# Backward loops of a gated delta-rule layer: one half's decayed state is added by TensorE, the other half runs half a step behind

### What is the reference?

```python
def step(S, inp):
    qt, kt, vt, at, gft = inp          # at = kt * gamma, gamma = -sigmoid(x @ Wg)
    bs1 = jnp.einsum('bhk,bhkv->bhv', kt, S)
    S1 = S + at[..., :, None] * bs1[..., None, :]
    S2 = jnp.exp(gft)[..., None] * S1
    bs2 = jnp.einsum('bhk,bhkv->bhv', kt, S2)
    S3 = S2 + at[..., :, None] * bs2[..., None, :] + kt[..., :, None] * vt[..., None, :]
    o = jnp.einsum('bhk,bhkv->bhv', qt, S3)
    return (S3, o)
...
out = jnp.stack([z, z, o], axis=2).reshape(B, 3 * N, H, HD)[:, -N:]   # two of three tokens are zero
...
x = x + attn(layernorm(x)); x = x + ffn(layernorm(x))                 # ffn: top-1 of 16 experts, and a shared one
```

### What does the change do?

VectorE's `next_state` for half 1 is left out, except in the steps that write to SBUF (steps 21 and 32). In its place TensorE multiplies the decayed plane of half 1 by the identity, in two quadrants, and accumulates it onto the y term that is already in the PSUM bank. TensorE issues that in the middle of its front work: the items ahead of it are those whose estimated cost sums to at most 1.6 us. Half 0 runs half a step behind half 1: on every engine its step i - 1 is worked off beside half 1's step i. The reciprocals of the norms (`rk_of`) move on VectorE from the end of a step to behind half 1's three-plane product. At the border of the two runs ScalarE's restart of both halves and its copy of the sums move accordingly.

```diff
--- before.py
+++ after.py
@@ -915,8 +915,6 @@
                         k_norm(n)
                     if kind == "rk" and n >= EARLY:
                         evict(kind, n, rks[:, 0:wide_of(n)], cols=wide_of(n))
-                        if i == L1 - 1:
-                            begin_again(0)
                     if kind == "c" and n >= EARLY:
                         evict(kind, n, yk_at[:, 0:wide_of(n)], cols=wide_of(n))
                     if kind == "ffn_w" and n == 0:
@@ -1062,22 +1060,29 @@
                 S.activation(ch_t[q % 2], ch_m[r][:, :, at:at + PIECE, :].rearrange("p j c i -> p c i j"), ACT.Copy
                              ).then_inc(s_cp, 1)
 
+            def copy_u(h, i):
+
+                act.wait_ge(s_uterm[h], i + 1)
+                act.wait_ge(s_bp[h], i + 1)
+                S.activation(ucopy[:, h], bank[2 * h + 1], ACT.Copy).then_inc(s_uc[h], 1)
+
             for i in range(NT):
                 for kind, n in uses(i):
                     if kind == "rk":
                         spread_rk(n)
-                for h in (1, 0):
-
-                    act.wait_ge(s_uterm[h], i + 1)
-                    act.wait_ge(s_bp[h], i + 1)
-                    S.activation(ucopy[:, h], bank[2 * h + 1], ACT.Copy).then_inc(s_uc[h], 1)
                 if i == L1:
+                    begin_again(1)
+                if i:
+                    copy_u(0, i - 1)
+                if i == L1:
+                    begin_again(0)
+                if i == L1 + 1:
                     copy_sums(b_out.rearrange("p (a b) -> p a b", a=2))
+                copy_u(1, i)
                 if i == PIECE_AT:
                     piece(0)
-                if i == L1 - 1:
-                    begin_again(1)
                 front(i)
+            copy_u(0, NT - 1)
             S.activation(warm[:, 2:3], eps[:], ACT.Silu)
             copy_sums(ucopy)
             for h in (0, 1):
@@ -1331,18 +1336,20 @@
 
             for i in range(1, NT + 1):
                 coming = 2 if i + 2 == NEED[2] else None
+                if i > 1:
+                    add_u_term(0, i - 2)
                 if i == NEED[2]:
                     p_of(2)
                 add_u_term(1, i - 1)
                 if coming is not None:
                     gate_keys(coming)
-                add_u_term(0, i - 1)
                 if i == NEED[1]:
                     p_of(1)
                 if coming is not None:
                     y_of(coming)
-                for h in (1, 0):
-                    v_times_u(h, i - 1)
+                if i > 1:
+                    v_times_u(0, i - 2)
+                v_times_u(1, i - 1)
                 if coming is not None:
                     y_keys(coming)
                 for n in range(EARLY, NG):
@@ -1361,6 +1368,8 @@
                     G.memset(early[:, late0:late0 + OTHERS.n * D], 0.0).then_inc(s_rowz, 1)
                 if i in (23, 27, NT - 1):
                     route_part((23, 27, NT - 1).index(i))
+            add_u_term(0, NT - 1)
+            v_times_u(0, NT - 1)
             first = NT + 2
 
             SCATTER_AT = [j + 2 if j < 4 else SHARED_EVERY * (j // 4) + j % 4 + 1 for j in range(OTHERS.n)]
@@ -1678,8 +1687,6 @@
                     if kind == "c" and n < EARLY:
                         c_keys(n)
                 for kind, n in uses(i - 1):
-                    if kind == "squares":
-                        rk_of(n)
                     if kind == "rk" and n < EARLY:
                         keys(n)
                 if i == 2:
@@ -1772,7 +1779,7 @@
                     dve.wait_ge(s_mout, 16)
                 if i in (L1, NT):
                     next_state(h, i - 1, state[:, h])
-                else:
+                elif h == 0:
                     next_state(h, i - 1, bank[2 * h])
 
             def step(h, i):
@@ -1785,19 +1792,25 @@
             centre_router()
             keys(1)
             c_keys(0)
+            u_term(1, 0)
+            y_term(1, 0)
             step(0, 0)
+            c_keys(1)
             for i in range(1, NT + 1):
-                u_term(1, i - 1)
-                y_term(1, i - 1)
+                move_on(1, i)
+                if i not in (L1, NT):
+                    step(1, i)
+                for kind, n in uses(i - 1):
+                    if kind == "squares":
+                        rk_of(n)
                 u_term(0, i - 1)
-                if i == 1:
-                    c_keys(1)
-                move_on(1, i)
                 y_term(0, i - 1)
                 if i == L1:
+                    step(1, i)
                     move_on(0, i)
                 if i < NT:
-                    step(1, i)
+                    u_term(1, i)
+                    y_term(1, i)
                 if i != L1:
                     move_on(0, i)
                 if i < NT:
@@ -2123,9 +2136,13 @@
                 pe.wait_ge(s_rv, 3)
                 filled("te", n, T.matmul(port("te", n)[0:1, 0:P], fb[OTHERS.name]["r_tf"], c["ident"], start=True, stop=True))
 
-            def front(i):
-
-                for kind, n in uses(i):
+            COST = dict.fromkeys(("K", "V", "Q", "F", "G", "c", "gate"), 0.86)
+            COST.update(xT=0.6, xaT=0.6, rowsT=0.6, xmT=0.6, squares=1.04, rk=1.05, ffn_w=0.6, logits=0.5, xmL=0.5,
+                        totals=0.6, ranks=0.6, te=0.2, woT=0.15, woR=0.1, woC=0.3)
+
+            def front(items):
+
+                for kind, n in items:
                     if kind == "te":
                         tile_experts(n)
                     if kind == "xT":
@@ -2297,12 +2314,29 @@
                                    stop=i + 1 in (L1, NT), tile_position=(r.start, to))
                 ins.then_inc(s_ba[h], 1)
 
+            def add_decayed(i):
+
+                pe.wait_ge(s_term[1], i)
+                pe.wait_ge(s_add[1], i)
+                for r in QUADS:
+                    ins = T.matmul(bank[2][r], c["ident"][r, r], decayed[r, 1], start=False, stop=True,
+                                   tile_position=(r.start, r.start), skip_group_check=True)
+                ins.then_inc(s_state[1], 1)
+
             for i in range(NT):
-                for h in (1, 0):
-                    sums(h, i)
+                if i:
+                    sums(0, i - 1)
+                sums(1, i)
                 if not i:
                     head_sum(1)
-                front(i)
+                work_now = uses(i)
+                first = next((k for k in range(len(work_now)) if sum(COST[w] for w, _ in work_now[:k + 1]) > 1.6),
+                             len(work_now))
+                front(work_now[:first])
+                if i + 1 not in (L1, NT):
+                    add_decayed(i + 1)
+                front(work_now[first:])
+            sums(0, NT - 1)
             for h in (1, 0):
                 add_sum(h, NT - 1)
             for b in (6, 7):
```

### What did one profiled run look like?

How to read it: one execution, slowest core, us unless ns; L and a number is a source line. 1 busy time by engine, 2 the same in 40 slices (tenths; PEclk the granted TensorE clock), 3 DMA queues, 4 the chain that set the end, 5 groups by cost and what they waited for, 6 DMA issues and landing times.

```text
span 557.4 us, 8082 instructions
## 1 busy us (share of the span) xinstructions
PE 470.6 (84%) x2372; PEld 228.6 (41%) x2372; DVE 469.9 (84%) x810; ACT 269.7 (48%) x566; POOL 384.5 (69%) x391
## 2 busy tenths in 40 slices
PE   7888768888888868679588889889999999978992
PEld 6633323333343322133145546554554435643441
DVE  4989999999999999999878899749999989844751
ACT  4567754455555545432254446553545542842440
POOL 3288797979797879873778633445777676767554
PEclk9799999999999998998799999999999999999997
DMA  6921114930000289000071112330010000124350
GB/s 167 213 70 33 25 47 125 302 89 1 2 0 2 80 240 321 2 0 2 0 217 44 45 46 67 105 81 24 29 30 28 20 0 8 52 84 142 103 137 19
DMA packets 40383, 41.85 MB, mean 75 GB/s; under 512 B 4537, under 2 KB 33591, under 8 KB 39961
## 3 DMA queue, kind: packets, MB, share of 16 engines
q1 hardware_dynamic: 36404, 34.82, 23.1%
q0 software_dynamic: 2896, 6.09, 3.6%
q10 hardware_dynamic: 1040, 0.43, 0.3%
HBM read 23.87 MB, written 17.99 MB: 75 GB/s over the span
## 4 chain that ended last, share of the span: by engine, by line
PE 35%; DVE 32%; POOL 13%; issue 13%; ACT 5%; DMA 2%; POOLq 0%; SPq 0%; DVEq 0%; ACTq 0%
DVE grown L1733 10%; POOL grown L1330 8%; DVE ps L1767 6%; PE ps L2336 5%; PE ps L2339 3%; PE ps L2361 3%; DVE grown L1755 3%; PE ps L2350 2%; PE ps L2256 2%; PE ps L2412 2%; DVE ps L1761 2%; PE ps L2240 2%; PE ps L2415 2%; PE ps L2413 2%; PE ps L2241 2%
## 5 line engine op out<-in xcount | busy, mean ns | idle before, releaser
L1733 DVE TENSOR_TENSOR grown<-ps,steps 128x1536 f32<-128x1536 f32 x64 | 112.0, 1752 | 1.5
L1330 POOL TENSOR_TENSOR grown<-grown 128x512 f32<-128x512 f32 x64 | 80.7, 1268 | 41.0 <-DVE grown L1755 40.9
L2277 PE MATMUL ps<-grown,cst 64*64 64x512 f32 x256 | 72.2, 642 | 40.4 <-DVE grown L1733 40.0
L1073 ACT ACTIVATE uv<-ps 128x512 f32<-128x512 f32 x64 | 38.2, 597 | 92.2 <-DVE grown L1755 90.6
L2296 PE MATMUL ps<-uv,cst 64*64 64x512 f32 x256 | 72.7, 647 | 2.3 <-POOL uv L1209 2.3
L2283 PE MATMUL ps<-grown,cst 64*64 64x512 f32 x256 | 68.5, 613 | 0.0
L1209 POOL TENSOR_TENSOR uv<-uv,steps 128x512 f32<-128x512 f32 x64 | 67.5, 1076 | 0.0
L1418 POOL TENSOR_TENSOR early<-state,qT 128x512 f32<-128x512 f32 x22 | 37.9, 1724 | 30.9 <-DVE state L1747 30.9
L2277 PEld LDWEIGHTS ps<-grown,cst 64*64 64x64 f32 x256 | 13.6, 137 | 82.6 <-DVE grown L1733 80.1
L1767 DVE TENSOR_TENSOR ps<-ps,grown 128x512 f32<-128x512 f32 x60 | 41.6, 694 | 6.1 <-POOL grown L1330 6.1
L1755 DVE TENSOR_TENSOR grown<-ps,steps 128x512 f32<-128x512 f32 x64 | 43.4, 678 | 2.2 <-PE ps L2277 2.1
(11 more groups left out here) (270 smaller groups left out, 1109.6 us busy)
## 6 DMA issues: line engine op xcount, KB each, us to landing
steps<-gate_up_proj SPq DMA_DIRECT2D x1, 4096.0 KB, 15.5
slot_rows<-no_row SPq DMA_DIRECT2D x1, 2570.0 KB, 13.3
xs_others<-zeros SPq DMA_DIRECT2D x1, 2496.0 KB, 10.8
steps<-xs_others SPq DMA_DIRECT2D x19, 128.0 KB, 2.2
ys_others<-e_y SPq DMA_DIRECT2D x19, 128.0 KB, 1.8
steps<-slot_rows SPq DMA_DIRECT2D x9, 257.0 KB, 3.1
early<-chain_m SPq DMA_DIRECT2D x4, 512.0 KB, 6.0
xf<-x SPq DMA_DIRECT2D x4, 495.0 KB
```

What stands on the lines that cost most here:

```text
L1073: S.activation(ucopy[:, h], bank[2 * h + 1], ACT.Copy).then_inc(s_uc[h], 1)
L1330: G.tensor_tensor(decayed[:, h], decayed[:, h], work[:, h, 1], ALU.add).then_inc(s_add[h], 1)
L1733: V.tensor_tensor(grown[:, :, h].rearrange("p e (x w) -> p e x w", w=HD), st, per_col(tile, FF, 3, h, HD), ALU.mult).then_inc(s_prod[h], 1)
L2277: ins = T.matmul(bank[2 * h + 1][r], c["block"][r, r], work[r, h, 1], start=True, stop=True, tile_position=(r.start, r.start))
```

### What were the times without the change?

| | before |
|---|---|
| median of three runs | 561.84 us |
| the profiled execution | 559.32 us |
| its span in the profile | 557.4 us |
| mean granted TensorE clock | 0.977 |
| VectorE busy in the span | 469.9 us (84%), 810 instructions |
| TensorE products | 470.6 us (84%), 2372 instructions |
| GpSimd | 384.5 us (69%), 391 instructions |
| ScalarE | 269.7 us (48%), 566 instructions |

### What did the forecast say?

The prediction took VectorE to set the pace in the backward loops: about 24 us at most (20.8 of work, about 3 of waits), less 10 us, gives a gain of 14: 561.8 - 14 = 548 us, range 539 to 557.

### Faster or slower?

Change in run time: +2.5%.

The changed kernel took 575.38 us (median of four runs, 574.21 to 577.77) against 561.34 us for the kernel before beside it: a ratio of 1.0252 (95% interval 1.0221 to 1.0284), so 14.0 us slower. The profiled execution took 576.22 us, its span is 574.3 us (before 557.4, in an execution of 559.32 us, 2 us under the median of its runs). Differences read from the spans of the profiled executions are 1 to 3 us larger here than those of the medians.

A forecast was written before the change was run, and what follows sets the result against it.

The forecast's parts named there:

- all on the path: VectorE in the backward loops: 30 x 0.69 = 20.8 us of additions and about 3 us of waits all shorten the time.
- The step of 8.07 us: One backward-loop step before the change, read between two launches of half 1's three-plane product.
- hides in most steps: TensorE's two added quadrant products, about 0.9 us per step, cost no time in most steps of the loops.
- the other side: TensorE, already at 35.71 of 40 us, limits every loaded step; the added 0.9 us outweighs VectorE's 0.69: 566 us.
- 10 us off for late sums and a full GpSimd: Deduction for sums about 1 us late in one step in four and GpSimd near 90% busy in shorter steps.
- The loop of half 1: New chain of product, sum, u term, GpSimd's addition and added product: 5.9 us, below VectorE's some 7 us a step.
- the 24 us at most: Upper limit of the gain in the backward loops: 20.8 us of VectorE work plus about 3 us of waits.

### Why was the prediction wrong?

The forecast was 14 us faster (548 us, range 539 to 557); the kernel became 14 us slower (575.38 us for 561.34). **The main cause is the half step, not the moved addition.** With half 0 half a step behind, but both additions on VectorE as before, the kernel took 581.15 us, 3.3% more than the kernel before: more than the whole loss, and TensorE's addition gave a part of it back.

The half step costs in two ways. First, on VectorE it puts half 0's work, and the front products behind it, after half 1's u term. In steps 2 to 5 this makes two VectorE products (0.68 us each, for the keys of a later group of steps) come too late for TensorE's and GpSimd's queues, which need them ahead of half 1's addition: VectorE idles 1.50 and then 4.78 us ahead of half 1's three-plane product, and the loop is 11 us behind by step 5. With these two products moved ahead on VectorE, and nothing else changed, the kernel took 566.17 us for 575.38: 9.2 us less (by the ratios to the kernel before, 1.0067 for 1.0252, some 10 us). Second, it leaves VectorE waiting at the border of the two runs and at the end; see below.

Point by point:

- *"The change takes one of two additions off VectorE, 20.8 us of work and about 3 us of waits, all on the path."* The work and the waits did go: 60 additions became 30, the 6.1 us of waits for GpSimd became 0.0. VectorE's work in a step fell from 7.28 to 6.80 us in the stretch from 110 to 190 us. "All on the path" was wrong there: the mean step did not become shorter, since TensorE had 7.55 us of work in the same step. The step of 8.07 us that the forecast read was also a long one; the mean from step 9 to 20 was 7.54.
- *"The added product takes about 0.9 to 1.1 us and hides in most steps."* The size was right (1.08 us in the timeline, 0.9 us more TensorE work in a step). "Hides" was wrong for steps 9 to 20: TensorE had 6.60 us of work in a step of 7.54, and 7.55 with the product, which is more than the 7.28 that VectorE had needed. A step went from 7.54 to 7.71 us, where 14 us less in 32 steps would be some 7.1. This was the mechanism of the other side that the prediction named (TensorE becomes the limit, 566 us), and it was at work, but it only ate the gain in these steps. That the kernel with the two products moved ahead took 566.17 us is chance: it still holds the costs of the half step at the border and the end. With all front work ahead of the added product TensorE had the same 7.5 us of work and the time was 568.21 us, so it is the amount; with all of it behind the product the time was 594.56 us, so the place can cost a lot more.
- *"10 us off for late sums and a full GpSimd."* VectorE waited 0.0 us for GpSimd; TensorE waited 13.3 us for it ahead of the added product, 5.35 us of them in the second stall, where GpSimd itself was held up by one of the two late products and not by its own load. The sums were late by more: ahead of the u and y terms VectorE's waits for TensorE rose from 3.3 to 29.4 us in all. The largest term had no line in the sum at all: what the half step does to the queues. The loop of half 1 was added up from its own lengths (5.9 us, fits in 7), and what stands ahead of each of its members on its own engine was left out. On TensorE half 0's two sums stand between the added product and half 1's sum; ahead of the added product stands a projection whose PSUM bank VectorE frees; on GpSimd a product that waits for VectorE. This is the step that failed.
- *No price for the border and for draining the half step.* With the half step but both additions on VectorE, and the two products moved ahead, the kernel took 574.92 us, 2.3% above the kernel before, without any added product. In its trace the last state of half 0 is written 5.14 us behind that of half 1, for 1.56 before, and 4.2 us are lost at the border of the two runs, where VectorE idles 4.4 us ahead of u and y terms for 0.16 before. Another 6.0 us are lost in the other steps. The trace shows these costs; they were not removed one by one, and the small moves that came with the half step (the reciprocals of the norms, ScalarE's work at the border) were not tried alone.
- *The gain of TensorE's addition itself.* Measured in the kernel with the two products moved ahead: 566.17 us with it, 574.92 without, each beside the kernel before 1.0067 and 1.0233, so some 9 us for the 24 us at most and 14 us forecast. It comes from the steps in which TensorE has little to do (20.77 of 30 us from 220 to 250 us before): from step 23 to 30 a step took 7.28 us with it and 8.14 without, and from step 9 to 20 it took 7.7 with it and 7.6 without. With the two late products left where the change put them, the addition was worth only 0.8% (575.38 us for 581.15; 1.0252 for 1.0333).

Put together in ratios to the kernel before: +2.3% for the half step, -1.7% for TensorE's addition, +1.9% for the two late products, +2.5% in all. Each part is the difference of two neighbouring runs, so the sum has to close and is no proof; in another order the parts have other sizes, as the 0.8% shows.

The Trainium skill says in "Trainium Architecture — The Big Picture" (section "Inside one NeuronCore") that each engine has its own instruction stream and that they meet only through semaphores. The traces here agree: GpSimd stood 4.30 us at one product while half 1's addition behind it was ready. The Trainium skill says in "Perfetto Trace Analysis" (section "Identifying the Most-Contended Engine") that occupancy names the limiting engine, but that TensorE's busy time is no good measure of how close it is to its peak. For VectorE this case agrees (77.21 of 80 us before). TensorE's busy time did point at the limiter here, though it says nothing of the peak: 78.39 of 80 us, and the step did not get shorter than that work with the front work split around the added product, all ahead of it or all behind it.

### What carries over to other kernels?

Before work is taken off the busiest engine, write down for the same stretch how much the second has, with what it is given: the gain ends where the two meet. Here VectorE fell from 7.28 to 6.80 us in a step, TensorE rose from 6.60 to 7.55, and the step did not get shorter. When two halves are shifted against each other, follow every item that shares a queue with them, also those that run once: ask for each wait which instructions stand ahead of it on that engine, and whether what they need now comes later. A pipeline offset is also paid at each border and at the end, so a loop of 32 steps in two runs gives back less than its steady step says.

### What did the runs show of the hardware?

TensorE's waits cost more here than their length. In the changed kernel TensorE stood idle for 5.35 us before 75.39 us; the granted clock was 0.66 from 70 to 80 us, between its two levels of 1.2 and 2.4 GHz, and the added product took 1.97 us against 1.08 at full clock, the next projection 2.07 against 1.12. With the two products moved ahead on VectorE the clock was 1.00 in the same stretch. The 9.2 us which that gave back therefore hold, it seems, the stalls (about 6.3 us of VectorE's idle time ahead of the two three-plane products) and what came after them; the two were not measured apart.
